# Graph attention with a residual and layer norm on one core: reordered setup, narrower sort values, and the one-hot comparison ahead of the clipping

**Profile.** The page is one execution under the profiler, slowest core; times in us unless marked ns, Lnnn a source line. Parts: engine busy times, 40 slices in busy tenths (PEclk is TensorE's granted clock), DMA queues, the critical chain, the costliest instruction groups (busy, mean ns, idle before and its releaser), DMA issues.

```text
span 1695.3 us, 56067 instructions
## 1 busy us (share of the span) xinstructions
PE 1471.6 (87%) x19964; PEld 1416.0 (84%) x19965; DVE 1469.2 (87%) x2980; ACT 1013.2 (60%) x1844; POOL 1017.8 (60%) x764
## 2 busy tenths in 40 slices
PE   4873998888888888889759999999999999999990
PEld 3752887888888787878749999999999999999990
DVE  6988998888889898898248999999999999999987
ACT  3341665665666565656536666666666666666654
POOL 6230677777767776777635555555555555555551
PEclk9665999999999999999979999999999999999995
DMA  5673899999999999999888777777777777777732
GB/s 166 227 272 130 306 352 363 342 345 365 346 339 350 350 345 338 364 362 345 331 302 267 242 244 245 246 243 242 243 241 245 245 246 244 243 242 241 244 114 57
DMA packets 159451, 465.03 MB, mean 274 GB/s; under 512 B 36994, under 2 KB 59266, under 8 KB 152244
## 3 DMA queue, kind: packets, MB, share of 16 engines
q1 hardware_dynamic: 123572, 301.16, 54.5%
q0 software_dynamic: 35840, 163.36, 24.1%
HBM read 271.21 MB, written 209.73 MB: 284 GB/s over the span
## 4 chain that ended last, share of the span: by engine, by line
PE 78%; DVE 10%; issue 6%; DMA 2%; SPq 2%; ACT 1%; POOL 0%; DVEq 0%; POOLq 0%; ACTq 0%
PE two_a L1133 14%; PE meta L1195 13%; PE two_b L1133 12%; PE sum_bank L1195 12%; PE two_a L1216 7%; PE two_b L1216 7%; PE one_d L1206 3%; PE one_c L1206 3%; PE meta L1151 2%; PE one_d L1162 2%; DMA work<-kv_table 1%; PE sum_bank L1115 1%; SPq L826 1%; DVE cols_work L1317 1%; DVE work L1472 1%
## 5 line engine op out<-in xcount | busy, mean ns | idle before, releaser
L699 POOL TENSOR_TENSOR work<-work 128x768 f32<-128x768 f32 x236 | 452.1, 1916 | 344.4 <-ACT work L941 344.4
L636 POOL DMA_INDIRECT sorted_rows<-work x448 | 503.7, 1124 | 212.0 <-issue 212.0
L1133 PE MATMUL two_a<-work 128*128 128x192 bf16 x2688 | 269.5, 252 | 83.9 <-issue 82.6
L1133 PEld LDWEIGHTS two_a<-work 128*128 128x128 f16 x2688 | 220.9, 100 | 104.4 <-issue 86.3
L904 ACT ACTIVATE work<-two_a 128x768 f32<-128x768 f32 x224 | 181.7, 811 | 184.4 <-PE two_a L1133 183.6
L1133 PE MATMUL two_b<-work 128*128 128x192 bf16 x2688 | 269.2, 252 | 0.0
L950 ACT ACTIVATE work<-work 128x1024 f32<-128x1024 bf16 x236 | 247.5, 1049 | 0.0
L1195 PE MATMUL meta<-work 128*128 128x100 f32 x1888 | 235.9, 278 | 0.9 <-DVE acc L1550 0.9
L1195 PE MATMUL sum_bank<-work 128*128 128x100 f32 x1888 | 235.2, 278 | 0.0
L1133 PEld LDWEIGHTS two_b<-work 128*128 128x128 f16 x2688 | 227.3, 100 | 7.1
L1583 DVE TENSOR_REDUCE work<-work 128x32 f32<-128x768 f32 x236 | 225.0, 953 | 8.2
(11 more groups left out here) (229 smaller groups left out, 2202.8 us busy)
## 6 DMA issues: line engine op xcount, KB each, us to landing
work<-sorted_rows SPq DMA_DIRECT2D x472, 392.0 KB, 3.5
work<-sorted_local SPq DMA_DIRECT2D x56, 1024.0 KB
sorted_rows<-pad_rows SPq DMA_DIRECT2D x49, 392.0 KB, 4.6
work<-kv_table SPq DMA_DIRECT2D x112, 144.0 KB
sorted_rows<-work POOLq DMA_INDIRECT x448
kv_table<-work SPq DMA_DIRECT2D x12, 576.0 KB, 3.4
work<-in_x SPq DMA_DIRECT2D x12, 192.0 KB, 3.8
sorted_local<-work SPq DMA_DIRECT2D x56, 8.0 KB
```

The costliest lines, as they stand in the source:

```text
L636: pool.indirect_dma_start(out=rows_dram, out_offset=bass.IndirectOffsetOnAxis(ap=place_now[:, p, u, b:b + 1], axis=0), in_=payload[:, p, u ...
L699: pool.tensor_tensor(now[:, :, 0:D].rearrange("p c (h f) -> p c h f", h=HEADS), blk[:, k, :, :, D:2 * D].rearrange("p m c (h f) -> p (m c) ...
L1133: mm = pe.matmul(to, picked[:, u % 2, k * P:(k + 1) * P], window[:, u, :, n, :], start=(n == 0), stop=(n == 2))
```

**Old kernel.**

- time, median of 3 runs: 1697.69 us (1693.71 to 1699.14)
- the profiled execution's own time: 1697.41 us
- its span in the trace: 1695.3 us
- busy: PE / PE weight load: 1471.6 us (87%) / 1416.0 us (84%)
- busy: DVE: 1469.2 us (87%)
- busy: ACT / POOL: 1013.2 us (60%) / 1017.8 us (60%)
- moved by DMA: 465.03 MB, mean 274 GB/s

**Computes.**

```python
def reference(x, src, dst, qW, kW, vW):
    q = (x[src] @ qW).reshape(e, 4, 24)
    k = (x[dst] @ kW).reshape(e, 4, 24)
    v = (x[dst] @ vW).reshape(e, 4, 24)
    exp_s = jnp.exp(jnp.clip(jnp.einsum('ehd,ehd->eh', q, k), -10.0, 10.0))
    norms = jax.ops.segment_sum(exp_s, src, num_segments=6250)[src]
    w = exp_s / (norms + 1e-08)
    res = jax.ops.segment_sum(w[:, :, None] * v, src, num_segments=6250).reshape(6250, 96)
    return _layernorm(x + (x + res), axis=-1)
```

**Modification.**

- The first stretch: the sources are loaded ahead of the targets and have a semaphore of their own; both casts of edge numbers to float move from VectorE to ScalarE; the first projection is put ahead of the turning of the second tile of x; the splitting of the sources is put ahead of the making of the selection tables.
- The values of an edge that go through the sort's matmuls are two 16-bit numbers, not four: the source tag together with the high bits of the target's distance from its group's base, and the distance's low ten bits (`dst_near`). What goes to the payload and to the picking on the path that runs here is the same as before. A second path for groups that span over 128 targets takes the numbers apart again; it isn't run on these edges and is left out below.
- The second phase: VectorE's one-hot comparison stands between the first addition and the clipping; the clipping follows it, and then the second addition.

```diff
--- before.py
+++ after.py
@@ -94,8 +94,10 @@
     assert all((FRONT + HALF_J - lag * PAIR) % ALIGN == 0 for lag in (LQ, LA)) and HALF_J % ALIGN == 0
     SORTED = NBLK * P
     AW = D + HEADS
-    NV = 4
-    TW = (NV - 1) * NCH
+    NV = 2
+    TW = NV * NCH
+    SPREAD_BITS, TAG_BITS = 10, 8
+    ROUND = 1.5 * 2.0 ** 23
     TI = FULL_NT // TSLOT
     assert TI % 2 == 0
     HALF = TSLOT // 2
@@ -156,12 +158,13 @@
         def columns(n):
             return cols_work[:, n, :].bitcast(F16).rearrange("p (g c) -> p g c", c=COLS)
 
-        src_tile, src_tag, dst_hi, dst_lo, dst_local, inner = (columns(n) for n in range(6))
+        src_tile, src_tag, dst_near, inner = (columns(n) for n in (0, 1, 2, 5))
         x_all = cols_work[:].rearrange("p a b -> p (a b)")[:, 0:NT * D].rearrange("p (t d) -> p t d", t=NT)
         run0 = sb("run0", [P, NG], F32)
         slot0 = sb("slot0", [P, NG], F16)
         step3 = sb("step3", [P, NG, 3], BF16)
         base_i = sb("base_i", [1, NG], I32)
+        base_f = sb("base_f", [P, NG], F32)
 
 
         tile_i = sb("tile_i", [1, FRONT + (JS + 1) * PER_J + 2], I32)
...
@@ -721,21 +750,26 @@
                 sp.dma_start(x_in[:, t % XRING], x[t * TSLOT * P:(t + 1) * TSLOT * P, :].rearrange("(s p) d -> p s d", p=P)
                              ).then_inc(x_loaded[t % XRING], 16)
+            def edges(flat, held, done):
+
+                sp.dma_start(held[EDGE_ROWS:ITERS - 1, :],
+                             flat[EDGE_ROWS * EIT:(ITERS - 1) * EIT].rearrange("(i e) -> i e", e=EIT)
+                             ).then_inc(done, 16)
+                sp.dma_start(held[ITERS - 1:ITERS, 0:EREST],
+                             flat[(ITERS - 1) * EIT:E].rearrange("(i e) -> i e", i=1)).then_inc(done, 16)
+
             rows_of_x(0)
-            for flat, held in ((src, edge_i), (dst, dest_i)):
-                sp.dma_start(held[0:EDGE_ROWS, :], flat[0:EDGE_ROWS * EIT].rearrange("(i e) -> i e", e=EIT)
-                             ).then_inc(edges_in, 16)
             for n, w in enumerate((wk, wv, wq)):
                 sp.dma_start(weights[0:D, n * D:(n + 1) * D], w).then_inc(loads, 16)
-
+            sp.dma_start(edge_i[0:EDGE_ROWS, :], src[0:EDGE_ROWS * EIT].rearrange("(i e) -> i e", e=EIT)
+                         ).then_inc(sources_in, 16)
             sp.wait_ge(dve_step, 2)
-            for flat, held in ((src, edge_i), (dst, dest_i)):
-                sp.dma_start(held[EDGE_ROWS:ITERS - 1, :],
-                             flat[EDGE_ROWS * EIT:(ITERS - 1) * EIT].rearrange("(i e) -> i e", e=EIT)
-                             ).then_inc(edges_in, 16)
-                sp.dma_start(held[ITERS - 1:ITERS, 0:EREST],
-                             flat[(ITERS - 1) * EIT:E].rearrange("(i e) -> i e", i=1)).then_inc(edges_in, 16)
-            for t in range(1, XRING):
+            edges(src, edge_i, sources_in)
+            rows_of_x(1)
+            sp.dma_start(dest_i[0:EDGE_ROWS, :], dst[0:EDGE_ROWS * EIT].rearrange("(i e) -> i e", e=EIT)
+                         ).then_inc(targets_in, 16)
+            edges(dst, dest_i, targets_in)
+            for t in range(2, XRING):
                 rows_of_x(t)
             for t in range(TI):
                 if t + XRING <= TI:
@@ -865,8 +899,11 @@
                 act.wait_ge(low_made, t + 1)
                 act.activation(q3[:, t * TSLOT:(t + 1) * TSLOT], parts3[:, t % 2, :, 2], ACT.Copy).then_inc(q_kept, 1)
+            def floats(held, ints, done):
+                act.wait_ge(done, 48)
+                act.activation(held[0:ITERS], ints[0:ITERS], ACT.Copy).then_inc(edges_f, 1)
+
             turned_x(0)
-            turned_x(1)
             for t in range(TI + 1):
                 if t >= 1:
                     mid(t - 1)
@@ -874,6 +911,11 @@
                     keep_q(t - 2)
                 if t < TI:
                     high(t)
+                if t == 0:
+                    act.wait_ge(dve_step, 2)
+                    floats(edge_f, edge_i, sources_in)
+                    turned_x(1)
+                    floats(dest_f, dest_i, targets_in)
                 for n in TARGETS_AT.get(t, ()):
                     act.wait_ge(turned_dst, n + 1)
@@ -909,7 +951,7 @@
                     act.wait_ge(sort_made, b1)
                     if not zero(b):
                         act.wait_ge(local_turned, b)
-                    act.activation(local_v[:, 0:QUAD * NCH].rearrange("p (u j) -> p u j", u=QUAD), sort_ps[:, :, TW:TW + NCH], ACT.Copy)
+                    act.activation(local_v[:, 0:QUAD * NCH].rearrange("p (u j) -> p u j", u=QUAD), sort_ps[:, :, NCH:TW], ACT.Copy)
                     act.activation(sorted_v[:, bass.ds(low_bits(act, b, 7), 1)].rearrange("p o u w -> p (o u) w"),
                                    sort_ps[:, :, 0:TW], ACT.Copy).then_inc(values_kept, 1)
                 if b is not None:
@@ -1070,8 +1112,12 @@
             turn_x(0)
             pe.wait_ge(loads, 48)
             for t in range(TI):
-                turn_x(t + 1)
-                project(t)
+                if t == 0:
+                    project(t)
+                    turn_x(t + 1)
+                else:
+                    turn_x(t + 1)
+                    project(t)
                 if t == 1:
                     sources()
                 if t in TARGETS_AT:
@@ -1245,11 +1291,18 @@
                                                 last3[0:NREST, :, 0], ALU.subtract)
                     ins.then_inc(rest_made, 1)
-            dve.wait_ge(edges_in, 96)
-            dve.tensor_copy(edge_f[0:ITERS], edge_i[0:ITERS]).then_inc(edges_f, 1)
             rest_of(0)
-            dve.tensor_copy(dest_f[0:ITERS], dest_i[0:ITERS]).then_inc(edges_f, 1)
             rest_of(1)
+
+            for n in range(4):
+                dve.wait_ge(turned_src, n + 1)
+                dve.tensor_copy(columns_of(col_i, n), turned_edges(n)).then_inc(kept_src, 1)
+            dve.wait_ge(kept_src, 4)
+            bits = edge_i.rearrange("p (g c) -> p g c", c=COLS)[:, 0:NG]
+            link(dve.tensor_scalar(bits, col_i, 7, LO - 1, ALU.logical_shift_right, ALU.bitwise_and))
+            link(dve.tensor_copy(src_lo, bits))
+            link(dve.tensor_single_scalar(bits, col_i, 7, ALU.logical_shift_right))
+            link(dve.tensor_copy(src_tile, bits))
             dve.wait_ge(consts, NCONST)
             last = slice(P - 32, P)
@@ -1267,17 +1320,6 @@
             link(dve.tensor_scalar(tail_col, place_i[:, 1:2], float(P), float(P * FULL), ALU.mult, ALU.add))
             link(dve.tensor_scalar(select_h, spread_h, next_col, None, ALU.is_equal))
             link(dve.scalar_tensor_tensor(select_h, spread_h, high_col, select_h, ALU.is_equal, ALU.subtract))
-
-
-            for n in range(4):
-                dve.wait_ge(turned_src, n + 1)
-                dve.tensor_copy(columns_of(col_i, n), turned_edges(n)).then_inc(kept_src, 1)
-            dve.wait_ge(kept_src, 4)
-            bits = edge_i.rearrange("p (g c) -> p g c", c=COLS)[:, 0:NG]
-            link(dve.tensor_scalar(bits, col_i, 7, LO - 1, ALU.logical_shift_right, ALU.bitwise_and))
-            link(dve.tensor_copy(src_lo, bits))
-            link(dve.tensor_single_scalar(bits, col_i, 7, ALU.logical_shift_right))
-            link(dve.tensor_copy(src_tile, bits))
             rest_of(2)
@@ -1292,22 +1334,23 @@
             dve.wait_ge(base_made, 1)
             dve.wait_ge(kept_dst, 4)
-            link(dve.tensor_tensor(dst_local, dcol_i, base_ps.unsqueeze(2).to_broadcast([P, NG, COLS]),
+            link(dve.tensor_tensor(dcol_i, dcol_i, base_ps.unsqueeze(2).to_broadcast([P, NG, COLS]),
                                    ALU.subtract))
             link(dve.tensor_copy(base_i[:], base_ps[0:1, :]))
+            link(dve.tensor_copy(base_f[:], base_ps))
             link(dve.tensor_reduce(flag_f[0:1], over_ps, AX.X, ALU.max))
             link(dve.tensor_scalar(flag_i[:], flag_f[0:1], float(P - 1), None, ALU.is_gt))
             def target_parts():
-                link(dve.tensor_single_scalar(bits, dcol_i, (1 << 20) - P, ALU.bitwise_and))
-                link(dve.tensor_copy(dst_hi, bits))
-                link(dve.tensor_single_scalar(bits, dcol_i, P - 1, ALU.bitwise_and))
-                link(dve.tensor_copy(dst_lo, bits))
+                link(dve.tensor_single_scalar(bits, dcol_i, (1 << SPREAD_BITS) - 1, ALU.bitwise_and))
+                link(dve.tensor_copy(dst_near, bits))
+                link(dve.tensor_scalar(dcol_i, dcol_i, SPREAD_BITS, TAG_BITS, ALU.logical_shift_right,
+                                       ALU.logical_shift_left))
             def source_tags():
                 link(dve.tensor_single_scalar(bits, col_i, P - 1, ALU.bitwise_and))
-                link(dve.tensor_scalar(src_tag, bits, 1.0, None, ALU.add))
+                link(dve.scalar_tensor_tensor(src_tag, bits, 1.0, dcol_i, ALU.add, ALU.add))
             def order(ns):
@@ -1462,7 +1505,7 @@
```

(56 more changed lines are left out.)

**Outcome.** Change in run time: -0.53%.

| | before | after |
|---|---|---|
| time, median of 16 runs each (least to most) | 1697.91 us (1693.16 to 1701.86) | 1690.08 us (1675.83 to 1695.46) |
| profiled execution: own time / span | 1697.41 / 1695.3 us | 1682.89 / 1681.1 us |
| busy: DVE / POOL | 1469.2 / 1017.8 us | 1403.1 / 915.3 us |

The change is faster: the ratio is 0.9947, with a 95% interval of 0.9928 to 0.9966. The forecast was 1701 us, 3 us slower than before, with a range of 1678 to 1717 us: the time lies in the range, but it moved the other way.

A forecast was written before the change was run, and what follows sets the result against it. It took VectorE's chain to bound the prologue, busy DMA engines the sort and full TensorE attention. 1697.7 - 11 (prologue) - 4 (sort) + 18 (attention) = 1701 us, range 1678 to 1717.

The forecast's parts named there:

- the attention term: Attention: second addition ends 0.14 us too late for full TensorE; 0.05 to 0.10 us a pair, 18 us slower over 236 pairs.
- the slack: Attention: 0.53 us between the second addition's end and TensorE's next sums, all taken as free before the change.
- The mechanism: Attention: the later second addition delays TensorE's sums; the delay returns after two pairs, costing a pair about half of it.
- the prediction's strongest other way: Attention: additions keep clear of TensorE, only the first two terms count, 1683 us; faster by over 0.3% had 0.39.
- The first stretch: Prologue: casts go to ScalarE, sources no longer wait for targets, the projection starts earlier; 11 us off.
- The cast's 8.51 us: Prologue: the cast of the edge numbers holds 8.51 us of the chain, which runs mostly on VectorE.
- The sort: Sort: 43 us of VectorE work goes and matmul columns halve, nearly all off the path with DMA 0.96 busy; 4 us off.

**Why the prediction was wrong.**

**The outcome and its cause.** The change takes 1690.1 us for 1697.9 us, a ratio of 0.9947 (0.9928 to 0.9966), because the sort starts 9.6 us earlier, at 137.4 us for 147.1 us by its first copy of turned places. The reordered first stretch alone, with two filler instructions that keep VectorE's later code in its place, took 1686.0 us beside 1694.1 us for the kernel before, a ratio of 0.9945 (0.9925 to 0.9964): it is the main cause. By the starts, 9.6 us off in the prologue and 2.8 us on over 236 pairs make 7 of the 7.8 us. The other two parts move little in time when they stand alone: the two values alone gave 0.9995 (0.9982 to 1.0009), the order of the second phase alone 1.0019 (1.0008 to 1.0031).

**The step that failed** was the attention term. The prediction said that the second addition would end 0.14 us too late for TensorE's next sums and that a pair would cost 0.05 to 0.10 us more, 18 us in all. It measured 0.012 us a pair, and +2.4 us on the median with that order alone. Two sizes in it were wrong, and they partly cancel.

The first is how far the addition moves. The prediction moved it by the one-hot's whole 0.67 us. In the kernel before, the second addition started 0.23 us after the clipping, of which it stood some 0.15 us waiting for the first addition of the same pair. Behind the one-hot that one is long done, and it follows the clipping after 0.08 us. The one-hot itself adds 0.60 us from its start to the next, since its record overlaps the next one's. So the addition ends 1.107 us after the first one's start, not 1.33; before it was 0.655, and it moved by 0.45 us.

The second is the slack. The 0.535 us from the addition's end to TensorE's weights are not all free: where TensorE plainly waits for the additions, 0.115 to 0.118 us still lie between, and no trace has less. So the slack was 0.42 us. In the kernel after, the gap is 0.115 to 0.116 us in every pair read: the slack is used up, and TensorE is held by the addition. But 0.45 us against 0.42 is only 0.03 us too late, and half of that is about what a pair lost. A tenth of a microsecond of lateness costs half of it in each of 236 pairs, 12 us in all, so the 0.11 us between 0.14 and 0.03 make most of the forecast's miss.

**The mechanism was right.** The second addition did come to bind TensorE. With both additions behind the clipping, the wait of 0.15 us was back, and a pair took 3.430 us: the time was 1724.3 us, a ratio of 1.0171 (1.0154 to 1.0188). From 3.309 us that is 0.12 us a pair for additions about 0.23 us later, the half that a delay costs when it returns after two pairs. So the prediction's strongest other way, that the additions keep clear of TensorE, isn't what happened either.

**The first stretch** was forecast at 11 us off. The first turned places come 9.6 us earlier in the whole change; by the traces of the parts, the reordered first stretch alone brings them 6.5 to 7.2 us forward and the two values alone 3.2 us, so 11 us was some 4 us too much for the reordering, and 1.4 us too much for all that happens ahead of the sort. One reading of it was wrong: the projection that began at 21.80 us was the second, not the first. The cast's 8.51 us I took as its price; a cast of the same size took 1.08 us once GpSimd's queue of index and fill writes was done, and 1.7 us on ScalarE. The Trainium skill, page "SBUF — State Buffer", section "SBUF: two separate sides", says that VectorE and GpSimd share one pair of ports as an exclusive lock: against any GpSimd operation for a VectorE operation in a two-port mode, and against one that reads SBUF for a VectorE operation with two SBUF inputs; who starts first keeps it. The cast has one input, so by that rule it waited for GpSimd only if it ran in a two-port mode, which no view shows. The trace agrees with a wait: GpSimd's index write of 1x49 numbers at 20.00 us took 1.07 us beside the cast and 0.17 us in the kernel after, so the cast seems to have run in its last microsecond, to 20.99 us, and to have held GpSimd up there. No run here took the writes away.

**The sort** was forecast at 4 us off. The 5.4 us between the profiled executions aren't shown to be the change's: with four values the 55 intervals took 662.4 to 667.2 us in six kernels' traces, with two values 661.4 to 663.5 us in three. The ranges overlap, and so do the times: with the new first stretch and the old order of the second phase, the kernel took 1682.2 us with two values (four runs, 1677.6 to 1685.8) and 1686.0 us with four and the two fillers (four runs, 1684.0 to 1689.9). A gain of 4 us, as forecast, is neither shown nor excluded. VectorE's lost work lay off the path for the most part, as was said: the two values alone gave a ratio of 0.9995.

**What the prediction didn't see** is that the parts don't add. The first stretch alone took 1707.8 us, a ratio of 1.0072 (1.0054 to 1.0090), although its sort ended 9 us earlier. One pair in eight took 4.48 us there for 3.30: an addition started 0.12 us late, GpSimd's product came to start 0.05 us ahead of the one-hot instead of 0.10 us behind it, and the one-hot took 1.99 us for 0.68. The average pair grew by 0.095 us, 22 us over 236 pairs. Two filler instructions at the start of VectorE's queue, nothing else in the code, took all of it away: 1686.0 us (on another chip, each beside its own kernel before). With the one-hot ahead of the clipping and no fillers the kernel took 1686.6 us, a ratio of 0.9956 (0.9939 to 0.9974), but its trace has no late addition, so what the order protects from didn't come up. In the whole change neither was needed: with the old order of the second phase it took 1682.2 us, a ratio of 0.9919 (0.9891 to 0.9948), and no one-hot was long.

That the new order is a safeguard is therefore argued, not shown. The product needs the clipped scores, and so can't start ahead of the one-hot that stands before the clipping; the product of the pair before still can. It did once with the new order alone, as the phase was filling: at 886.05 us a one-hot took 1.54 us behind a product that had started 0.48 us earlier. Where no late start comes, the order costs 2.4 us by the medians when it stands alone; in the whole change the ratios are 0.9947 with it and 0.9919 without, with intervals that overlap.

**Open** is what the 0.17 us of idle ahead of the late addition are. They depend on the code's place, no record names them, and no run looked inside them. Open too is why the kernel after spreads over 20 us, from 1675.8 to 1695.5 us, when the one before spreads over 9: only one of those executions has a trace.

**What to carry to other kernels.**

When an operation moves in a queue, add up the starts, not the durations, and look for a short wait of the moved operation on its own predecessor: it disappears when something stands between, and a slack of some tenths of a microsecond is decided by it. Take from a gap what is always left of it where one engine plainly waits for the other, 0.12 us here, before calling the rest slack. Where two engines slow each other, look for who starts first and by how much: a lead of 0.10 us is a coin that an edit elsewhere can turn, so let the order follow from the data where that is cheap. And when a part tried alone contradicts the whole, compare the pairs one by one before blaming the part.

**What the runs showed of the hardware.**

VectorE's one-hot (bf16, 128x1024, two inputs in SBUF) and GpSimd's product (f32, 128x768) take turns. Apart they take 0.68 and 1.49 us; with the one-hot first by 0.10 us the product takes 1.93 us, with the product first by 0.05 us the one-hot takes 1.99 us and ends 0.55 us behind it. The Trainium skill, page "SBUF — State Buffer", section "SBUF: two separate sides", says that of a VectorE operation with two SBUF inputs and a GpSimd operation that reads SBUF the one that starts first gets the ports for its whole length and the other is blocked. The traces agree but for 0.13 to 0.14 us: each of the two ended that much sooner than if it had begun only at the other's end.

From the end of a VectorE addition to the TensorE weight load that waits for it pass 0.115 to 0.118 us, in each of the 190 pairs read in the kernel after and in that with the new order alone.

The place of an engine's code can put 0.17 us of idle, where 0.06 us are normal, into a turn of a loop, once in its eight pairs. The loop of the second phase was the same, instruction by instruction; two instructions fewer ahead of it brought the late start in front of an addition, two fillers took it away.
